# Products of the identity with itself in the routing of a perceiver layer's expert stage

## What was changed

A helper issues products of the 128x128 fp32 identity with itself into bank 0; no engine reads them, and `up(0)` later overwrites the bank. PE runs 6 of them after the turn of the seventh token tile, 18 ahead of its wait for the ranks' operands, 28 ahead of its wait for the token table's, 18 ahead of its wait for the score table's (behind its wait for `tables_ready`), and 6 between the turn of the first gathered tile and `up(0)`.

```diff
+            def idle_products(n):
+
+                for _ in range(n):
+                    pe.matmul(banks[0][:, 0:P], ident[:], ident[:], start=True, stop=True)
+
             for i in range(NT, NT + 3):
                 if i < NT + 2:
                     turn_x3(i - 2)
+                    if i == NT:
+                        idle_products(6)
                 gate(i - 3)
 
+            idle_products(18)
             pe.wait_ge(ranks_asked, 1)
...
+            idle_products(28)
             pe.wait_ge(casts_ready, 1)
...
             def cast_scores():
 
+                idle_products(18)
                 pe.wait_ge(scores_asked, 1)
...
             cast_scores()
             turn_x(0, 0, True)
+            idle_products(6)
             up(0, True)
```

## The program it belongs to

```python
# x: (2, 512, 512); every expert: 512 -> 1024 -> 512; 8 experts, two per token
x = x + xattn(layernorm(x), ctx, lens)                  # W_in, depool
x = x + local_attention(layernorm(x))                   # w_qkv, 16 heads, w_out

def ffn(input):
    logits = jnp.einsum('bsd,de->bse', input, Wg)
    probs = jax.nn.softmax(logits, axis=-1)
    top_vals, top_idx = jax.lax.top_k(probs, 2)
    top_vals = top_vals / jnp.sum(top_vals, axis=-1, keepdims=True)
    onehot = jax.nn.one_hot(top_idx, 8)
    mask, scores = jnp.sum(onehot, axis=2), jnp.sum(onehot * top_vals[..., None], axis=2)
    xm = input[None] * jnp.moveaxis(mask, -1, 0)[..., None]
    h = jax.nn.relu(jnp.einsum('ebsd,edh->ebsh', xm, W1) + b1[:, None, None, :])
    y = jnp.einsum('ebsh,ehd->ebsd', h, W2) + b2[:, None, None, :]
    return jnp.sum(y * jnp.moveaxis(scores, -1, 0)[..., None], axis=0)

x = x + ffn(layernorm(x))
```

## Where the time went without the edit

| what | value |
|---|---|
| time, median of 3 runs | 575.4 us (574.63 to 576.08) |
| the profiled execution's own time, and its span | 575.85 us, 574.1 us |
| PE, DVE, ACT, POOL busy | 81%, 60%, 37%, 27% of the span |
| granted PE clock, share of full: 255 to 260 us, 260 to 265, 265 to 290 | 1.00, 0.59, 0.50 |
| granted PE clock: 290 to 295 us, 295 to 320 | 0.84, 1.00 |
| PE's idle time before the ranks' products, the token table's, the score table's, `up(0)` | 4.22, 6.97, 4.86, 1.41 us |
| PE's idle time before the last two turns of token tiles (x) | 1.64, 1.68 us |
| DVE idle before it copies the logits; its split of weights ahead of that | 0.23 us; 2.28 us from 264.08 us |
| last operation of DVE ahead of the release of the score table's part (`tile_after`) | 281.03 us, 0.16 us long |
| DMA of the first gathered rows | 4.05 us from 281.27 us |
| score table's products (L1536) | from 284.15 us |
| the next `up`'s 24 products; the turn of four blocks in the third tile | 5.46 us; 0.44 us |

### One profiled run, no edit

The page is one execution under the profiler, slowest core; times in us unless marked ns, Lnnn a source line. Parts: engine busy times, 40 slices in busy tenths (PEclk is TensorE's granted clock), DMA queues, the critical chain, the costliest instruction groups (busy, mean ns, idle before and its releaser), DMA issues.

```text
span 574.1 us, 10644 instructions
## 1 busy us (share of the span) xinstructions
PE 464.8 (81%) x3130; PEld 363.7 (63%) x3131; DVE 342.2 (60%) x512; ACT 210.0 (37%) x252; POOL 154.2 (27%) x177
## 2 busy tenths in 40 slices
PE   0786896999998999994289999999999999997100
PEld 0563555878765555873168888888888887785100
DVE  3939767684784777887766776662566637431010
ACT  0766553211115555433055444541444525221110
POOL 1538045000001222000212444353343433322321
PEclk9798988999999999995589999999999999998755
DMA  8950002000000000476267898985479867853645
GB/s 276 393 216 1 1 0 115 33 2 1 1 1 1 2 2 2 174 248 202 74 239 231 230 311 264 303 279 160 106 235 315 278 176 219 260 132 107 156 67 164
DMA packets 34500, 85.77 MB, mean 149 GB/s; under 512 B 4928, under 2 KB 4928, under 8 KB 34432
## 3 DMA queue, kind: packets, MB, share of 16 engines
q1 hardware_dynamic: 26608, 71.11, 35.1%
q0 software_dynamic: 5152, 12.06, 10.7%
q10 hardware_dynamic: 2704, 2.12, 1.4%
HBM read 74.54 MB, written 12.85 MB: 152 GB/s over the span
## 4 chain that ended last, share of the span: by engine, by line
PE 65%; DVE 15%; ACT 8%; DMA 5%; issue 4%; POOL 0%; POOLq 0%; PEldq 0%; SPq 0%; DVEq 0%; ACTq 0%
PE bank L1584 19%; PE head_banks L1610 18%; ACT probsT L724 5%; DVE neg_max L1011 4%; PE head_banks L1411 3%; PE head_banks L1437 3%; PE bank L1397 3%; PE head_banks L1629 3%; PE bank L1386 3%; PE bank L1306 2%; PE bank L1508 2%; DMA x_res<-in_x_dram 2%; DMA x_gath<-x_rows,gather_at 2%; DMA sum_rows<-y_sb,add_at 2%; PE head_banks L1558 2%
## 5 line engine op out<-in xcount | busy, mean ns | idle before, releaser
L1036 DVE TENSOR_TENSOR w_lo<-w_raw,w_hi 128x2048 f32 (+1 forms) x32 | 72.5, 2289 | 15.6 <-ACT w_hi L735 15.6
L1584 PE MATMUL bank<-w_hi,xT_hi 128*128 (+1 forms) x152 | 61.8, 407 | 4.1 <-issue 2.6
L1610 PE MATMUL head_banks<-w_hi,hT_hi 128*128 x152 | 61.7, 406 | 3.8 <-DVE hT_lo L1198 3.8
L767 ACT ACTIVATE y_sb<-y_sb,score_col 128x512 f32<-128x512 f32 x23 | 16.6, 723 | 129.8 <-DVE y_sb L1209 129.8
L735 ACT ACTIVATE w_hi<-w_raw 128x2048 f32 (+1 forms) x32 | 60.5, 1912 | 6.8 <-DMA w_raw<-in_L_ffn_W_dram 3.9
L1610 PE MATMUL head_banks<-w_hi,hT_lo 128*128 x152 | 60.1, 396 | 0.0
L1584 PE MATMUL bank<-w_lo,xT_hi 128*128 (+1 forms) x152 | 60.0, 395 | 0.0
L1610 PE MATMUL head_banks<-w_lo,hT_hi 128*128 x152 | 59.8, 393 | 0.0
L1209 DVE TENSOR_TENSOR y_sb<-head_banks,b_row 128x512 f32<-128x512 f32 x23 | 15.9, 692 | 59.5 <-PE head_banks L1610 40.8
L1011 DVE TENSOR_REDUCE neg_max<-head_banks 128x8 f32<-128x2048 f32 x16 | 36.7, 2292 | 20.1 <-PE head_banks L1411 20.1
L1584 PE MATMUL bank<-w_hi,xT_lo 128*128 (+1 forms) x152 | 47.4, 393 | 0.0
(11 more groups left out here) (265 smaller groups left out, 977.5 us busy)
## 6 DMA issues: line engine op xcount, KB each, us to landing
w_raw<-in_L_ffn_W_dram SPq DMA_DIRECT2D x34, 1024.0 KB, 5.8
b_row<-in_L_ffn_b_dram SPq DMA_DIRECT2D x23, 512.0 KB, 5.2
b_row<-in_L_ffn_b_dram SPq DMA_DIRECT2D x23, 256.0 KB, 4.3
ctx_sb<-in_ctx_dram SPq DMA_DIRECT2D x2, 2048.0 KB, 19.2
wq_raw<-in_L_attn_w_qkv_dram SPq DMA_DIRECT2D x4, 768.0 KB, 18.3
sum_rows<-x_res SPq DMA_DIRECT2D x9, 256.0 KB, 4.6
x_res<-in_x_dram SPq DMA_DIRECT2D x2, 1024.0 KB, 9.1
x_rows<-x SPq DMA_DIRECT2D x8, 256.0 KB, 3.0
```

The lines of the kernel that those rows point to most:

```text
L1036: dve.tensor_tensor(w_lo[:, bass.ds(base + q * QCOLS, QCOLS)], w_raw[:, q % 2, :], w_hi[:, bass.ds(base + q * QCOLS, QCOLS)].bitcast(F32), ...
L1584: last = pe.matmul(banks[a], x_part[:, k, :], w[:, bass.ds(s + k * H + a * 512, 512)], start=(k == 0 and x_part is xT_hi and w is w_hi), s ...
L1610: last = pe.matmul(banks[4], h_part[:, k, :], w[:, bass.ds(s + DC * H + k * D, D)], start=(k == 0 and h_part is hT_hi and w is w_hi), stop ...
```

## A guess before measuring

DVE's chain of small operations was taken to set the path from the last gates to up(0). Starting 1.35 us sooner plus DVE's idle 0.57 us gave 1.9 us saved, so 573.5 us, range 572.2 to 575.4.

## Timing with the edit

The kernel now needs 0.92% more time.

The kernel became slower: 580.63 us (579.83 to 581.51, 4 runs) against 575.33 us (574.63 to 576.08, 4 runs), a ratio of 1.0092 with a 95% interval of 1.007 to 1.0115, that is 5.3 us (4.0 to 6.6). The profiled execution took 581.51 us, with a span of 579.8 us; 574.1 us before, so 5.7 us more.

What follows compares the result with a forecast made beforehand.

Steps and rivals of the forecast that it cites:

- The new products fill those waits, so I expect the clock to hold: Between the last gates and up(0): products in PE's waits keep the granted clock, which fell at 260 to 265 us, at full.
- The price of a product: Each 128-column fp32 product makes two records of 0.11 us, estimated at 0.215 us a product.
- All fit except the fourth: Blocks of 1.3, 3.9, 6.0, 3.9, 1.3 us against waits of 1.7, 4.2, 7.0, 4.9, 1.4; fourth ends about 1 us late.
- What the clock could give: up(0) starts 1.35 us sooner and is 2 us shorter, but only DVE's idle 0.57 us remains of its gain; sum 1.9.
- The tiles behind it carry it to the end: Behind up(0), tiles run back to back on PE, so the routing's gain of 1.9 us reaches the kernel's end.
- The other side: Clock falls before tables_ready: 18 products take up to 7.7 us, first turn 3 us late, about 578 us; slower at 0.09.

## Looking back

### Why the prediction was wrong

**Main cause.** The time went up because PE, running in its program's order, was still at products that nobody reads when the operands that it had been waiting for were there. At half clock 18 products took 6.8 us where 4.2 us had been free ahead of the ranks, and 5.65 us behind a point only 2.9 us ahead of the score table's operands. DVE, which sets the pace of the routing, got the ranks 3.4 us late, and the first gathered tile was turned 4.9 us late (4.7 to 5.0 over two traces of each kernel). With the blocks cut to 0, 9, 16, 6 and 3 products, so that they end in time at half clock, the ratio to the kernel before was 1.0001 (0.9973 to 1.003).

**"The new products fill those waits, so I expect the clock to hold": this step failed.** It rested on a misreading, that PE had mostly waited from 260 to 265 us of the kernel before, where the clock fell: the fall at 260.9 us lay in a wait, but PE showed as busy for 3.32 of these 5.00 us. In the changed kernel the clock fell at 258.8 us, as the first block began, and stayed at half until 272.5 us, 13.7 us in which PE showed no idle time: 6 products, gates, a turn, gates, products. It rose only some 5.5 us into the unbroken second block. It fell again at 282.7 us, in a wait of 2.03 us that the change leaves open, and at 299.8 us, after PE had waited 2.01 us for DVE. Nor is the wait of 1.64 us ahead of the seventh tile's turn the one reason: with products there as well, and no wait over 0.34 us in that stretch, the clock still fell at 264.4 us, while PE ran gates of 8 moving columns. In all four traces that have the second block with the first, the second ran mostly at half clock. What brought the clock down in this stretch stays open: no run isolated it.

The Trainium skill, "TensorE: Matmul & The Clock Gate", Part 1, has the clock throttled by default and released by activity. The rise within an unbroken block of products agrees with that (at 272.5 us, after 5.5 us of them), though the 8 us ahead of the block, in which PE showed as busy too, brought no rise. The same section of the Trainium skill warns that a kernel's number of slow products varies from run to run; the trace agrees: the first block took 2.46 and 2.27 us in two traces of the changed kernel, and 1.50 us with the first two blocks alone, where the program up to there is the same.

**The price of a product was right, at the clock that was assumed.** The estimate was 0.215 us; the 28 products ahead of the token table ran at full clock and took 0.232 us each, those of the second block ahead of the rise 0.42. Of the five blocks, forecast at 1.3, 3.9, 6.0, 3.9 and 1.3 us, the first, second and fourth took 2.46, 6.81 and 5.65 us, the third and fifth 6.50 and 1.50 us. "All fit except the fourth" held for the third and fifth only; the first, with the gates behind it at half clock (1.72 us instead of 0.96), put the logits 1.3 us later, the second the ranks another 2.1.

**What the clock could give was small, and that part held.** The prediction said that `up(0)` at full clock gains next to nothing, as two weight splits of DVE stand between it and its reader. DVE read it right behind those splits, with its old wait of 0.57 us gone; of the first turn's delay of 4.90 us the turn and `up(0)` together gave back 1.1. The gates did gain where the clock held: with the first two blocks alone the logits came 0.77 us sooner, against 0.6 forecast.

**"The tiles behind it carry it to the end" was roughly right.** The routing ended 5.0 us later and the median rose by 5.3. That these two agree is in part luck: on another chip the routing's part grew by 3.9 us and the median by 2.5 (0.4 to 4.6). The part behind the routing grew by 1.7 and 2.5 us in the two pairs of traces, but two executions of the kernel before differ by 3.2 us there, so whether the change costs something there stays open.

**The other side was named, and too small.** The sentence on the slower outcome had the mechanism, the clock low in front of a block, and it came as said in the wait ahead of the fourth block (5.65 us instead of 3.9). But it saw that block alone, and gave 578 us and, to any slower outcome, 9 in 100. The trace of before had shown the clock low through this whole stretch; so a sum of all blocks at that clock belonged beside the one at full clock, with a like chance.

### What to carry to other kernels

Work put into a wait is free only while it ends before the wait does, on an engine that runs in order; size it by the slower clock, or it will be the next thing that everyone waits for. Before paying to keep a clock up, read what a faster engine would give at the end of the stage: here by the forecast some 2 us, against blocks that could overrun by as much each. A stretch in which the trace shows an engine busy throughout can be at half clock all the same, as the 12 us from 260 us on were here; look at the granted clock itself in the stretch, and in more than one execution.

### What was not expected of the hardware

PE showed as busy for 12.00 of 12.00 us from 260 to 272 us while its granted clock was 0.50, with gates of 8 moving columns and fp32 turns among the products; in another trace the clock fell in the middle of such gates.

The same program meets the changes of clock at different places: in two executions of the kernel before, the low stretch began 0.5 and 1.7 us ahead of the last token tile's normalization and lasted 30.7 and 34.1 us; `up(0)`, during which it ended, took 7.49 and 8.49 us.
